# The fourth head's scores behind the row of 32-row matmuls

**Profile.** How to read it: one execution, slowest core, us unless ns; L and a number is a source line. 1 busy time by engine, 2 the same in 40 slices (tenths; PEclk the granted TensorE clock), 3 DMA queues, 4 the chain that set the end, 5 groups by cost and what they waited for, 6 DMA issues and landing times.

```text
span 4059.8 us, 51297 instructions
## 1 busy us (share of the span) xinstructions
PE 3845.4 (95%) x19892; PEld 2112.4 (52%) x19892; DVE 2527.1 (62%) x3730; ACT 2098.9 (52%) x3377; POOL 429.5 (11%) x330
## 2 busy tenths in 40 slices
PE   3899999999999999999999999999999999999987
PEld 3446464464645546464464645546464464645534
DVE  2765766657666565766657666565766657666534
ACT  1254655546465454655546455454655546455463
POOL 2110202001020110201001020110202001020000
PEclk9799999999999999999999999999999999999998
DMA  2211201112020211101112021211101111021100
GB/s 66 61 32 45 50 22 42 32 45 50 22 53 22 63 32 45 50 22 42 32 45 50 22 51 24 63 32 45 50 22 42 32 45 50 22 51 25 52 1 11
DMA packets 55202, 158.54 MB, mean 39 GB/s; under 512 B 14800, under 2 KB 17584, under 8 KB 54960
## 3 DMA queue, kind: packets, MB, share of 16 engines
q1 hardware_dynamic: 54960, 155.26, 14.5%
HBM read 36.91 MB, written 16.78 MB: 13 GB/s over the span
## 4 chain that ended last, share of the span: by engine, by line
PE 81%; DVE 10%; ACT 4%; issue 2%; POOL 1%; DMA 0%; SPq 0%; ACTq 0%; DVEq 0%
PE lin L561 13%; PE lin L672 12%; PE lin L675 10%; PE lin L650 10%; PE maxp L614 10%; PE lin L694 9%; DVE mx L1156 6%; PE lin L614 4%; PE maxp L561 3%; PE lin L813 3%; PE lin L580 2%; ACT pr L902 2%; PE lin L658 2%; DVE sq L1135 1%; PE maxp L622 1%
## 5 line engine op out<-in xcount | busy, mean ns | idle before, releaser
L902 ACT ACTIVATE pr<-lin 128x512 f32<-128x512 f32 x2048 | 1075.3, 602 | 799.9 <-PE lin L650 797.5
L1156 DVE TENSOR_REDUCE mx<-maxp 128x1 f32<-128x512 f32 x1680 | 1103.3, 684 | 516.8 <-PE maxp L614 513.2
L650 PE MATMUL lin<-qs,ks 97*128 97x512 f32 x2048 | 779.9, 428 | 64.5 <-ACT pr L902 59.2
L614 PE MATMUL maxp<-ks,qs 96*128 96x512 f32 x1680 | 731.4, 456 | 36.9 <-DVE mx L1156 29.9
L1156 DVE TENSOR_REDUCE mx<-lin 128x1 f32<-128x512 f32 x624 | 425.0, 681 | 218.2 <-PE lin L614 215.9
L650 PEld LDWEIGHTS lin<-qs,ks 97*128 97x128 f32 x2048 | 383.8, 190 | 331.4 <-ACT pr L902 212.4
L672 PE MATMUL lin<-pr,vals 128*32 128x512 f32 x4096 | 549.1, 608 | 0.0
L675 PE MATMUL lin<-pr,ones 128*32 128x512 f32 x4096 | 539.5, 599 | 0.0
L614 PEld LDWEIGHTS maxp<-ks,qs 96*128 96x128 f32 x1680 | 322.9, 196 | 411.0 <-DVE mx L1156 313.1
L561 PE MATMUL lin<-act,w_s 128*128 128x512 f32 x1536 | 377.6, 400 | 3.4 <-DVE act L1228 3.4
L561 PEld LDWEIGHTS lin<-act,w_s 128*128 128x128 f32 x1536 | 287.9, 188 | 82.0 <-issue 13.1
(11 more groups left out here) (145 smaller groups left out, 3936.6 us busy)
## 6 DMA issues: line engine op xcount, KB each, us to landing
qs<-xc SPq DMA_DIRECT2D x192, 128.0 KB, 2.4
ks<-y SPq DMA_DIRECT2D x192, 128.0 KB, 2.4
qs<-act SPq DMA_DIRECT2D x192, 128.0 KB, 2.3
ks<-act SPq DMA_DIRECT2D x192, 128.0 KB, 2.4
xc<-in_x SPq DMA_DIRECT2D x16, 1024.0 KB, 5.0
xin<-in_x SPq DMA_DIRECT2D x16, 1024.0 KB, 7.1
out_y<-y SPq DMA_DIRECT2D x32, 512.0 KB, 2.8
xc<-in_w SPq DMA_DIRECT2D x2, 512.0 KB, 4.6
```

What stands on the lines that cost most here:

```text
L614: last = pe.matmul(bank, q[:, t * P:t * P + P], k[:, columns(n)], start=True, stop=True)
L650: pe.matmul(score_banks[unit % 3], ks[0:NEG + 1, h, kt * P:kt * P + P], qs[0:NEG + 1, h, columns(n)], start=True, stop=True).then_inc(scor ...
L902: nc.scalar.activation(probabilities(unit), score_banks[unit % 3], ACT.Exp, scale=SCALE).then_inc(exp_done, 1)
L1156: V.tensor_reduce(mx[:, n, item:item + 1], bank, AX.X, ALU.max).then_inc(ring_read, 1)
```

**Starting point.**

| | us |
|---|---|
| median of 3 runs | 4070.55 (4064.92 to 4073.18) |
| profiled execution, its own time | 4061.78 |
| its span | 4059.8 |
| TensorE busy | 3845.4 (95%) |
| VectorE busy | 2527.1 (62%) |
| ScalarE busy | 2098.9 (52%) |
| GpSimd busy | 429.5 (11%) |
| one maximum on VectorE, line 1156, mean | 0.684 |
| one exponential on ScalarE, line 902, mean | 0.602 |

**Computes.**

```python
# layer 0, per image: x_flat is 1024 tokens x 256 channels
q, k, v = split(layer_norm(x_flat, g1, beta1) @ w_qkv.T)
attn = softmax(einsum('bhqd,bhkd->bhqk', q, k) * HEAD_DIM ** -0.5)
y = x_flat + einsum('bhqk,bhkd->bhqd', attn, v) @ w_proj.T + b_proj
y = y + relu(layer_norm(y, g2, beta2) @ w1.T + b1) @ w2.T + b2
# layer 1: f, g, h are 32 x N projections of y
logits = einsum('bcq,bck->bqk', f, g)
x0 = einsum('bck,bqk->bcq', h, softmax(logits))
return (x0 @ wv + bv) * gamma + y
```

**Patch.** In each step the row `step_pv` of the step before is issued between the third and the fourth head's scores, with the third and fourth part of the ring's uses behind the fourth scores. In step 15, the last of the first group (`s == STEPS - 1`), parts 1 to 3, the "turn" among them, stand behind the fourth scores as before, and so behind the row now. ScalarE's and VectorE's programs are unchanged.

```diff
                     head_scores(pl, it, s // STEPS, s % STEPS, 2)
                     if s != STEPS - 1:
                         beside(1)
+                    if s > 0:
+                        step_pv(pl, it, (s - 1) // STEPS, (s - 1) % STEPS)
                     head_scores(pl, it, s // STEPS, s % STEPS, 3)
                     if s == STEPS - 1:
-                        beside(1, 2, 3)
-                    else:
-                        beside(2)
-                    if s > 0:
-                        step_pv(pl, it, (s - 1) // STEPS, (s - 1) % STEPS)
-                    if s != STEPS - 1:
-                        beside(3)
+                        beside(1)
+                    beside(2, 3)
                 step_pv(pl, it, GROUPS - 1, STEPS - 1)
```

**After the run.** The kernel needs nearly the same time, 0.5% more.

| | before | after |
|---|---|---|
| median, us | 4070.1 | 4090.28 |
| lowest to highest, us | 4064.92 to 4073.18 | 4084.87 to 4091.91 |
| profiled execution, its own time, us | 4061.78 | 4087.61 |
| span, us | 4059.8 | 4085.6 |

The changed kernel is slower: the ratio is 1.005, with a 95% interval of 1.0035 to 1.0064, so about 20 us. The forecast was 4083 us and slower.

The account below looks back on a forecast made before the run. TensorE was taken to bound the kernel, busy 135.48 of 140 us in a stretch of attention. The terms 4070.6 - 37 + 16 + 6 + 32, less a little for overlapping waits, gave 4083 us, range 4050 to 4118 us.

Parts of the forecast that it names:

- ScalarE's waits ahead of the fourth scores: Outside the middle of attention: the fourth score's wait for the first score's exponential vanishes, 2.3 us an image, 37 us over 16.
- The forecast's exception: Behind the row the fourth score's wait is hidden, except where the row itself waits for the copy of the sums; no size.
- VectorE would have 0.23 us less in a burst: Two last groups of maxima: less time to free three banks, 0.15 to 0.2 us in about 12 steps, 32 us.
- the way of the transposed maxima: Middle of attention: only six projection matmuls cover it; about 1.5 us more, less 0.5, so 1.0 an image, 16 us.
- the last row would wait for its exponential: End of attention: the last row stands only two or three matmuls behind its score; 0.4 us an image, 6 us.
- Its two large terms: ScalarE's waits removed outside the middle of attention, -37 us, and VectorE's shorter time to free three banks, +32 us.
- The other side that the forecast named: VectorE's margin suffices, its term is zero, ScalarE's waits vanish in full: about 4054 us; chance 0.26 for faster by over 0.2%.

**Why the forecast of a small loss was right, and its terms were too small.**

What was done: in every attention step the fourth head's scores, and with them the third part of a ring of other uses (mostly score blocks whose maxima VectorE takes), went behind the row of 32-row matmuls. The attention of an image has 32 steps, and a step's time is taken here from one row to the next. The kernel went from 4070.1 to 4090.3 us.

The main cause is VectorE's lateness in freeing the ring's three banks. Between two rows TensorE issues a burst of four or five maxima with scores in between. The change takes one block of scores out of the middle of that burst and puts it at the burst's head, where it delays VectorE's first block by 0.23 us and the last ones gain nothing. Swapping only these two behind the row, the maxima first and then the fourth scores, took 46 us away (4043.9 us) and brought the steps of five maxima back from 4.40 to 4.16 us. About 14 of the 46 us are less time at half clock in the profiled executions, with one low-clock stretch at the beginning of attention in place of ten. The second proof is the length of a maximum: with maxima over half the columns in both kernels (0.42 in place of 0.68 us) the changed order is 38 us faster than the old one, not 20 slower, so VectorE's time is worth 58 us to the difference.

Point by point:

- That ScalarE's waits ahead of the fourth scores would vanish: right, and undersized. The forecast gave 2.3 us an image, 37 in all, counting only a few held weight loads of one image. At full clock the steps that became shorter give 3.8 us, about 61 over 16 images. It is put down to these waits without a run that isolates them, and in three steps (0.25 us each) a wait for VectorE went as well. The largest part is 1.49 us in step 24, where the copy of the sums, a logarithm and a guess stood ahead of an exponential. The forecast's exception, the row that waits for the copy of the sums, is there too: 12.4 us over the run.
- That VectorE would have 0.23 us less in a burst: right in mechanism, and the term that was sized too small, 2 us an image and 32 in all for about 12 steps of 0.15 to 0.2. Seven steps of five maxima lost 0.21 to 0.24 each, as forecast. But steps 2, 5 and 26, where VectorE has side work between the maxima, lost 2.0 us together, moved work left out. All of it makes 3.7 us an image at full clock, about 59 over 16.
- The clock wasn't in the forecast. In 10 of 15 images the longer VectorE wait in step 2 is followed by a stretch at 1.2 GHz, and step 3, which is 0.25 us shorter than before without it, is 0.89 longer in the mean. In the profiled executions low-clock time rose by 11.7 us in all, about 6 us of work at half speed; that the medians hold such a share isn't shown.
- That the way of the transposed maxima, through VectorE and a DMA to the second group's scores, would stand uncovered, because the transpose now comes behind the row: right. Forecast was a wait of 1.5 us; the first scores of the second group waited 1.14 us on TensorE. The 3.44 us that the forecast took for this way were not all its own: it takes at most 2.81. Forecast 1.0 us an image net, measured 0.6, because the fourth scores' wait of step 15 was saved too. Putting step 15 back gave 0.50.
- That the last row would wait for its exponential: right, 0.4 us forecast and 0.3 measured. (From the row before it to this last row it is 0.75 us longer, but 0.47 of that is a block of scores and one of maxima that now stand there.) Putting the last step back in its old order made the end 2.0 us longer.
- Not in the forecast: between attention and the next image 0.65 us an image were added, some 7 us of them in all where the feed-forward waits for VectorE.
- The forecast came out at +13 us where +20 was measured. Its two large terms were little more than half of their true size and have opposite signs (-37 and +32 for about -61 and +59), so their errors cancel. That is luck, and the total was nearer than its parts.

The other side that the forecast named, 4054 us with VectorE's term at zero, is what the swap behind the row came near to from below: 4043.9 us with 2.8 of the 3.7 us of that term gone and less time at half clock.

What stays open: what share the clock has in the medians, why the same waits are followed by a low clock in one image and not in another, and what the rest of the 10 us between images is.

**What to carry to other kernels.**

When a matmul is moved across a long block, ask two things of every engine it feeds: how much sooner or later does its first input come after the block, and how many slots does its buffer's release get before the next use. Here the order behind the block (first a block for the engine with the least slack, then the one for the engine that has time) was worth 46 us, more than the move itself. When the time between two marks is compared, look first whether the same work stands between them: here 0.75 us of apparent loss at the end was to two thirds moved work. Moving half of a pattern can be far worse than moving all of it (4166 and 4186 against 4090 us), since side work on other engines hangs on the same place in their queues; and an order that is restored in one step alone can pay both prices.

**What the runs showed of the hardware.**

- A weight load that is held only until its matmul could start, with no idle time on TensorE, makes the next matmul 0.11 us late (0.34 in place of 0.23 us). A table of idle times doesn't show it; the distance from row to row does.
- A row of 32-row matmuls costs TensorE a little at its end, in both orders and whatever follows: the next matmul starts 0.97 us after the row's second half, where one half follows the other in 0.88, and the one behind it 0.34 us later in place of 0.23. The 0.84 us that the weight loads sit idle there are no price; TensorE is working the row's last matmuls. The Trainium skill, "TensorEngine Tiling (Array Packing)", section "Key Properties", says that changing the tiling mode drains TensorE. The trace has this small delay at the place; no run isolates its cause.
- Two matmul waits of 0.59 and 0.81 us on VectorE, close together, were followed by a stretch at half clock, in which the row's first half took 1.71 us in place of 0.88. In 4 of 14 images no such stretch followed; in the one shown above the same two waits of 0.59 and 0.81 us stand.
